# Feed-forward stage rebuilt behind a 16-head attention: weight rounding moved to middle heads, norms read from PSUM on ScalarE, rounding on VectorE alone

## The diff under test

The 20 weight-rounding steps move to heads 7, 9, 11 and 13, five to a head. The attention projection is written with tokens on the partitions (32 matmuls of 128x128 a chunk in place of 8 of 128x512 and a transpose), and the residual is added on TensorE through the identity; the down product does the same. Both norms take their statistics from PSUM on VectorE and are applied on ScalarE. The projection, norm and rounding of chunk 0 and the projection of chunk 1 are placed in the slots of the last head. GpSimd keeps the division and the last multiply of the hidden values; all four rounding steps are on VectorE. The diff, cut to its core:

```diff
-PEEL = 7
+QUANT_HEADS, QUANT_SLOTS = (7, 9, 11, 13), (3, 5, 8, 12, 17)
...
+        def quantise(v, n):
+            part, step = divmod(n, 10)
+            w = wraw[:, 0:6 * C] if part == 0 else wraw[:, 6 * C:6 * C + I]
+            if n == 0:
+                v.wait_ge(t_in, 16 * 7)
+            else:
+                v.wait_ge(wquant, n)
+            fp4_step(v, w, w, w, wb, 6 * C if part == 0 else I, step).then_inc(wquant, 1)
...
+        def attend(pe, c, first, end):
+            if first == 0:
+                if c:
+                    pe.wait_ge(xn_rd, c)
+                else:
+                    pe.wait_ge(mx_reduced, H * NM)
+            for k in range(first, end):
+                pe.wait_ge(tr_done, NC4 * k + c + 1)
+                for t in range(4):
+                    a = 512 * c + P * t
+                    pe.matmul(bank_a[:, P * t:P * t + P], ot(k)[:, a:a + P], wp_sb[:, k, :], start=(k == t == 0), stop=False,
+                              skip_group_check=True)
+            if end == H // 2:
+                if c == 0:
+                    pe.wait_ge(xbp_ready, 1)
+                for t in range(4):
+                    last = pe.matmul(bank_a[:, P * t:P * t + P], id32[:], xb[:, 4 * c + t, :], start=False, stop=True,
+                                     skip_group_check=True)
+                last.then_inc(att_ready, 1)
...
+        def gate_up(pe, c, t):
+            b = st[t % 2]
+            if t == 0:
+                pe.wait_ge(xqt_rd, c + 1)
+            if 4 * c + t < 2:
+                pe.wait_ge(exp_done, H * NG - 1 + t)
+            else:
+                pe.wait_ge(hid_rd, 4 * c + t - 1)
+            x = xqt[c % 2][:, P * t:P * t + P]
+            pe.matmul(b[:, 0:I], x, wgu[:, 0:I], start=True, stop=True)
+            pe.matmul(b[:, 512:512 + I], x, wgu[:, I:2 * I], start=True, stop=True).then_inc(gu_ps, 1)
...
+        def stats(v, x=None, z=None):
+            tiles = []
+            if x is not None:
+                v.wait_ge(att_ready, x + 1)
+                tiles += [(n, bank_a[:, P * n:P * n + P]) for n in range(4)]
+            if z is not None:
+                v.wait_ge(z_ps, z + 1)
+                tiles += [(4 + n, ov[:, P * n:P * n + P]) for n in range(4)]
+            for n, tokens in tiles:
+                last = v.bn_stats(bn[:, n, :], tokens)
+            link(v, last)
+            for n, _ in tiles:
+                last = v.bn_aggr(mv[:, n, :], bn[:, n, :])
+            link(v, last)
+            s = stat_tiles(x is not None, z is not None)
+            link(v, v.tensor_scalar(ve[:, s], mv[:, s, 1], EPS, None, ALU.add))
+            v.reciprocal(ve[:, s], ve[:, s]).then_inc(var_rd, 1)
...
+        def centre(v, b, xs, zs):
+            v.wait_ge(std_rd, b + 1)
+            s = stat_tiles(xs, zs)
+            v.scalar_tensor_tensor(shift[:, s], mv[:, s, 0], -1.0, rstd[:, s], ALU.mult, ALU.mult).then_inc(shift_rd, 1)
+        def norm_x(act, b, c):
+            act.wait_ge(shift_rd, b + 1)
+            for t in range(4):
+                last = act.activation(xb[:, 4 * c + t, :], bank_a[:, P * t:P * t + P], ACT.Identity, bias=shift[:, t:t + 1],
+                                      scale=rstd[:, t:t + 1])
+            last.then_inc(xn_rd, 1)
...
+        def quantise_x(v, c):
+            x1 = xb[:, 4 * c:4 * c + 4, :].rearrange("p t c -> p (t c)")
+            v.wait_ge(xn_rd, c + 1)
+            for step in range(4):
+                link(v, fp4_scale_step(v, x1, xmax[:], xscale[:], xinv, 4 * C, step))
+            link(v, fp4_divide(v, x1, xa, xinv, 4 * C))
+            for step in range(4):
+                link(v, fp4_round_step(v, xa, xbb, 4 * C, step))
+            if c:
+                v.wait_ge(xqt_ps, c)
+            fp4_multiply(v, xa, xq, xscale[:], 4 * C).then_inc(xq_rd, 1)
...
+        def round_hid(v, c, k):
+            v.wait_ge(ha_rd, 2 * c + k + 1)
+            for step in range(3):
+                link(v, fp4_round_step(v, tile_pair(qa, k), tile_pair(qb, k), NH, step))
+            fp4_round_step(v, tile_pair(qa, k), tile_pair(qb, k), NH, 3).then_inc(hr_rd, 1)
...
+        def project_down(pe, c):
+            if c:
+                pe.wait_ge(zn_rd, c)
+            else:
+                pe.wait_ge(norm_done, H * NCH)
+            for t in range(4):
+                pe.wait_ge(hqt_rd, 4 * c + t + 1)
+                for n in range(3):
+                    rows = min(P, I - P * n)
+                    pe.matmul(ov[:, P * t:P * t + P], hqt[0:rows, t, P * n:P * n + P], wd[0:rows, n, :],
+                              start=(t == n == 0), stop=False, skip_group_check=True)
+                last = pe.matmul(ov[:, P * t:P * t + P], id32[:], xb[:, 4 * c + t, :], start=False, stop=True,
+                                 skip_group_check=True)
+            last.then_inc(z_ps, 1)
+        def beside_heads(engine, eng, u):
+            h, s = divmod(u, NG)
+            if engine == "dve" and h in QUANT_HEADS and s in QUANT_SLOTS:
+                quantise(eng, len(QUANT_SLOTS) * QUANT_HEADS.index(h) + QUANT_SLOTS.index(s))
+            s = u - (H - 1) * NG
+            if engine == "pe":
+                if s in (3, 4, 5):
+                    turn_weights(eng, s - 3)
+                if 2 <= s <= 8:
+                    attend(eng, 0, s - 2, s - 1)
+                if s == 9:
+                    attend(eng, 0, 7, 8)
+                if s == 15:
+                    turn_x(eng, 0)
+                if 13 <= s <= 18:
+                    attend(eng, 1, s - 13, s - 12)
+                if s == 19:
+                    attend(eng, 1, 6, 8)
+                if s in (20, 21):
+                    gate_up(eng, 0, s - 20)
+                if s == 22:
+                    gate_up(eng, 0, 2)
+                    gate_up(eng, 0, 3)
+            elif engine == "act":
+                if s in (3, 4, 5):
+                    keep_weights(eng, s - 3)
+                if s == 10:
+                    root(eng, 0, True, False)
+                if s == 11:
+                    norm_x(eng, 0, 0)
+                if s == 15:
+                    keep_x(eng, 0)
+                if 20 <= s <= 21:
+                    silu(eng, 0, s - 20)
+                if s == 22:
+                    silu(eng, 0, 2)
+                    silu(eng, 0, 3)
+                    root(eng, 1, True, False)
+                    norm_x(eng, 1, 1)
+            elif engine == "dve":
+                if s == 10:
+                    stats(eng, x=0)
+                if s == 11:
+                    centre(eng, 0, True, False)
+                if s == 12:
+                    quantise_x(eng, 0)
+                if s == 20:
+                    stats(eng, x=1)
+                if s == 21:
+                    gated(eng, 0, 0)
+                    hid_scales(eng, 0, 0)
+                if s == 22:
+                    gated(eng, 0, 1)
+                    centre(eng, 1, True, False)
+                    hid_scales(eng, 0, 1)
...
-                pool.wait_ge(hround, 5 * c + 3)
-                for step in (2, 3):
-                    fp4_round_step(pool, tile_pair(qa, 1), tile_pair(qb, 1), NH, step).then_inc(hround_pool, 1)
-                    pool.wait_ge(hround_pool, 2 * c + step - 1)
                 for k in range(2):
-                    if k == 0:
-                        pool.wait_ge(hr_rd, c + 1)
+                    pool.wait_ge(hr_rd, 2 * c + k + 1)
                     if c:
-                        pool.wait_ge(hqt_ps, 2 * c)
+                        pool.wait_ge(hqt_ps, 4 * (c - 1) + 2 * k + 2)
...
+            for c in range(NC4):
                 if c:
+                    silu(act, c, 2)
+                    silu(act, c, 3)
+                if c + 1 < NC4:
+                    keep_x(act, c + 1)
+                    silu(act, c + 1, 0)
+                    silu(act, c + 1, 1)
+                keep_hid(act, c, 0)
+                keep_hid(act, c, 1)
+                root(act, c + 2, c + 2 < NC4, c > 0)
+                if c + 2 < NC4:
+                    norm_x(act, c + 2, c + 2)
+                if c:
+                    norm_z(act, c + 2, c - 1)
+                keep_hid(act, c, 2)
+                keep_hid(act, c, 3)
+            root(act, NC4 + 2, False, True)
+            norm_z(act, NC4 + 2, NC4 - 1)
...
+            for c in range(NC4):
                 if c:
+                    gate_up(pe, c, 2)
+                    gate_up(pe, c, 3)
+                if c + 2 < NC4:
+                    attend(pe, c + 2, 0, 4)
                 if c + 1 < NC4:
+                    turn_x(pe, c + 1)
+                    gate_up(pe, c + 1, 0)
+                    gate_up(pe, c + 1, 1)
+                if c + 2 < NC4:
+                    attend(pe, c + 2, 4, 8)
+                for t in range(4):
+                    turn_hid(pe, c, t)
+                project_down(pe, c)
...
+            for c in range(NC4):
+                if c:
+                    gated(v, c, 0)
```

(239 more changed lines are left out.)

116 lines of the change are left out of this document (11 added, 105 removed).

## What the kernel has to compute

```python
# x: (1, 2048, 128), 16 heads of 64, I = 352, blocks of 16 for the FP4 rounding
x = layernorm(x + attention(x) @ Wp + bp)        # causal, with a relative bias
def fp4_quant_dequant(x):                        # along the last dimension
    scale = maximum(max(abs(block)) / 6, 1e-12)
    return nearest_of_grid(block / scale) * scale
def fp4_linear(x, w):
    return fp4_quant_dequant(x) @ fp4_quant_dequant(w).T
h = silu(fp4_linear(x, w_gate)) * fp4_linear(x, w_up)      # (2048, 352)
x = layernorm(x + fp4_linear(h, w_down))
```

## The kernel as it stood

| | |
|---|---|
| median of three runs | 921.94 us |
| the profiled execution | 921.53 us, span 919.7 us |
| busy: PE, VectorE, ScalarE, GpSimd | 796.5, 739.5, 634.1, 658.1 us |
| chain that ended last | PE 63%, VectorE 27%, issue 6% |
| mean granted TensorE clock | 0.953 of full speed |

### Profiler output for the unedited kernel

One profiled execution on the slowest core, in us unless ns is written; L12 is line 12 of the kernel. 1 busy time (PEld: TensorE's weight loads), 2 busy tenths in 40 slices (PEclk: granted clock), 3 DMA queues, 4 the chain that ended last, 5 costly groups with the idle time before them and its releaser, 6 DMA issues.

```text
span 919.7 us, 27620 instructions
## 1 busy us (share of the span) xinstructions
PE 796.5 (87%) x11063; PEld 619.8 (67%) x11063; DVE 739.5 (80%) x1641; ACT 634.1 (69%) x814; POOL 658.1 (72%) x413
## 2 busy tenths in 40 slices
PE   3568999999999999999999999999999989777373
PEld 1337777777777777877777777777777777434242
DVE  4796888878888888888788878888888896588775
ACT  3346788787878787878788878877878877322220
POOL 3326788788878887888888787978797989224242
PEclk8699999999999999999999999999999999989766
DMA  8331122112212130213030303030303000000000
GB/s 250 93 91 30 40 60 59 40 48 51 72 27 66 33 86 14 77 22 96 3 91 7 97 3 96 2 97 1 97 2 94 2 1 2 1 0 1 12 12 23
DMA packets 65529, 43.72 MB, mean 48 GB/s; under 512 B 42652, under 2 KB 52860, under 8 KB 65404
## 3 DMA queue, kind: packets, MB, share of 16 engines
q1 hardware_dynamic: 64176, 41.35, 17.3%
q10 hardware_dynamic: 1228, 0.59, 0.2%
HBM read 7.16 MB, written 1.08 MB: 9 GB/s over the span
## 4 chain that ended last, share of the span: by engine, by line
PE 63%; DVE 27%; issue 6%; ACT 1%; SPq 1%; POOL 1%; DMA 0%; DVEq 0%; ACTq 0%; POOLq 0%
PE max_scores L405 11%; PE scoresT L439 9%; PE scoresT L440 9%; DVE max_parts L581 7%; PE out_acc L461 7%; PE out_acc L466 7%; PE out_acc L464 6%; PE misc L379 5%; DVE score_operands L506 3%; PE misc L389 2%; PE misc L425 2%; PE misc L474 2%; DVE qk_lo L568 2%; DVE probs L783 1%; DVE out_pair L602 1%
## 5 line engine op out<-in xcount | busy, mean ns | idle before, releaser
L562 POOL TENSOR_TENSOR probs_parts<-probs,probs_parts 128x1024 f16<-128x1024 f32 (+1 forms) x320 | 584.6, 1850 | 149.7 <-ACT probs_parts L541 149.7
L581 DVE TENSOR_REDUCE max_parts<-max_scores 128x1 f32<-128x512 f32 (+2 forms) x576 | 369.3, 656 | 61.7 <-PE max_scores L405 38.8
L534 ACT ACTIVATE probs<-scoresT 128x1024 f32<-128x1024 f32 (+1 forms) x320 | 286.3, 895 | 163.5 <-DVE scoresT L523 97.9
L541 ACT ACTIVATE probs_parts<-probs 128x1024 f16<-128x1024 f32 (+1 forms) x320 | 296.3, 926 | 0.0
L439 PE MATMUL scoresT<-score_operands 128*128 128x256 f16 (+1 forms) x1152 | 263.7, 268 | 5.6 <-DVE score_operands L506 3.5
L440 PE MATMUL scoresT<-score_operands 128*128 128x256 f16 (+1 forms) x1152 | 257.0, 268 | 0.0
L461 PE MATMUL out_acc<-v_head,probs_parts 128*128 128x65 f16 x2176 | 236.1, 193 | 7.3 <-DVE out_pair L602 3.1
L464 PE MATMUL out_acc<-v_head,probs_parts 128*128 128x65 f16 x2176 | 236.4, 193 | 0.0
L466 PE MATMUL out_acc<-v_head,probs_parts 128*128 128x64 f16 x2176 | 235.9, 195 | 0.0
L405 PE MATMUL max_scores<-score_operands 128*128 128x512 f16 (+3 forms) x640 | 215.5, 348 | 12.2 <-DVE max_parts L581 11.5
L461 PEld LDWEIGHTS out_acc<-v_head,probs_parts 128*128 128x128 f16 x2176 | 205.9, 98 | 25.2 <-issue 9.1
(11 more groups left out here) (155 smaller groups left out, 764.0 us busy)
## 6 DMA issues: line engine op xcount, KB each, us to landing
v_head<-v_then_out SPq DMA_DIRECT2D x16, 520.0 KB, 5.5
score_operands<-qk_hi SPq DMA_DIRECT2D x32, 256.0 KB, 3.3
score_operands<-qk_hi SPq DMA_DIRECT2D x64, 128.0 KB, 3.1
score_operands<-qk_lo SPq DMA_DIRECT2D x64, 128.0 KB, 3.0
probs<-band_scratch SPq DMA_DIRECT2D x1, 1152.0 KB, 7.4
probs_parts<-band_scratch SPq DMA_DIRECT2D x1, 1152.0 KB, 10.4
x_tokens<-in_L_attn_x_dram SPq DMA_DIRECT2D x4, 256.0 KB, 3.9
out_dram<-probs SPq DMA_DIRECT2D x4, 256.0 KB, 2.2
```

Source lines behind the costliest of these rows:

```text
L534: act.activation(pr[:, g % NR, 0:n], st[g % 2][:, 0:n], ACT.Exp, scale=exp_scale).then_inc(exp_done, 1)
L541: act.activation(ph[g % 4][:, 0:n], pr[:, g % NR, 0:n], ACT.Copy).then_inc(hi_done, 1)
L562: pool.tensor_tensor(pl[g % 4][:, 0:n], pr[:, g % NR, 0:n], ph[g % 4][:, 0:n], ALU.subtract).then_inc(lo_done, 1)
L581: v.tensor_reduce(dst, src, AX.X, ALU.max).then_inc(mx_reduced, 1)
```

## Forecast, written ahead of the run

TensorE was taken to bound the heads and VectorE the feed-forward stage. From 921.9 us, 34 come off and 16 come back (8 for weight rounding, 8 for waits and short matmuls): 904 us, range 888 to 920.

## Timing with the edit

Run time went up by 1.0%.

The changed kernel takes 930.0 us (median of four runs, 929.6 to 932.51) against 922.35 us before (median of four, 920.37 to 923.11). The measured ratio is 1.0102, with an interval of 1.0082 to 1.0122; that of these two medians is 1.0083. It is slower by about 1%, 8 to 9 us.

What follows compares the result with a forecast made beforehand.

Steps and rivals of the forecast that it cites:

- The heads are bound by TensorE, the stage behind them by VectorE: Heads: TensorE busy 19.68 of 20 us; feed-forward stage, some 130 us long: VectorE carries the chain, 17.33 of 20.
- 34 us leave the stage: Feed-forward stage behind the heads: work leaving VectorE, with drain and pipelining, was to take off 34 us.
- the residual adds: Stage behind the heads: 7 VectorE adds of 0.69 us go, 4.9 us.
- the scaling passes: 28 passes of 342 ns go from VectorE to ScalarE, 9.6 us, about 8 of it in the stage.
- the early work of chunk 0: Chunk 0's other work on x, its product and scales, moves from the stage into the last head, about 11 us.
- the rounding beside GpSimd: Stage: rounding adds double from 8 to 16 but take about 0.95 us, not 2.24: 15.2 against 17.9, 2.7 off.
- 7 for the pipelining: Stage behind the heads: drain and pipelining were to give about 7 us more.
- The weight rounding costs 8 us in the middle heads: About 25 us of VectorE weight rounding falls into heads with some 3 us free in 20; a third lost, 8 us.
- 8 us come back by waits at the statistics and for SiLU: 36 short projection matmuls a chunk, VectorE waits at statistics and product, and a clock falling to 0.59 cost 8 us.
- The work put into the last head is free there: Last head: chunk 0's early work moves in, about 11 us, with no cost for it there in the sum.
- The strongest way to the other side: Weight rounding delays TensorE in four heads by 25 us and in-order waits cost 15: about 928 us; slower 0.08.

## Review

### Why the prediction was wrong

The main cause of the slowdown: the rebuilt TensorE program puts a chunk's third and fourth gate and up products behind the down product of the chunk before, where the kernel before had them in front. VectorE, which needs them next, then waits. With that order alone turned round the changed kernel took 914.27 us instead of 930.0; with that order put into the kernel before (and ScalarE's to match), it took 940.13 us instead of 920.6.

The forecast missed in two places. By stretches of the span it had 8 us more in the middle heads, nothing in the last head and 26 us less in the stage behind (34 off, 8 back): 18 us less in all. Measured were 5.1 more, 17.1 more and 13.4 less: 8.8 us more. Of the 26.8 us between them 12.6 lie in the stage and 17.1 in the last head, less 2.9 in the middle.

1. *The heads are bound by TensorE, the stage behind them by VectorE.* Right for the kernel before. After the change no engine's work sets the length of that stage: of 118 us VectorE was busy 69.94 and TensorE 72.16.

2. *34 us leave the stage: the residual adds, the scaling passes, the early work of chunk 0, the rounding beside GpSimd, 7 for the pipelining.* About right as work, wrong as time. VectorE's busy time in the stage fell by 27.0 us (96.97 to 69.94), which is the sum of the terms without the 7 for pipelining. The 704-column add came out at 0.89 us, 0.95 was forecast; the other terms were not measured singly.

3. *The weight rounding costs 8 us in the middle heads.* It cost 5, and the term forgot the other side: without it the last head is shorter. With that move alone the kernel took 921.56 us against 920.37 before, no difference beyond the noise: 4.5 us more in the middle, 5.8 less in the last head.

4. *8 us come back by waits at the statistics and for SiLU.* This is the step that failed in the stage, mis-sized. The sum had VectorE idle 1 us longer there (8 more for waits, 7 less by pipelining); it was idle 13.0 us longer. Its wait for SiLU is 23.5 us instead of 12.3, and 5.5 us of waiting for the projection at the statistics are new; 3.6 us of waits for GpSimd are gone. With the products ahead of the down product the wait for SiLU is 8.5 us, and VectorE is idle 31.7 us in the stage, less than the 35.0 of the kernel before. So the order of the products is what the term missed. I had read the new loops engine by engine for what they do and did not compare the place of each product with the kernel before, though the diff shows it in the first lines of TensorE's loop. What stands ahead of the products is the down product itself, and through it the second norm on ScalarE, whose bank it needs. TensorE idles for that norm (4.82 us at 857 to 862) and goes on at a granted clock of 0.50 to 0.53, the lower level of 1.2 GHz most of the time, till 867 us.

5. *The work put into the last head is free there.* This step failed too: it was put at nothing. VectorE has time there, but by step 1 it is TensorE that bounds a head, and the early work gave TensorE a second projection, chunk 0's transposes and its four gate and up products, beside the first projection in its new form. The last head grew from 45.2 to 62.3 us, and from 39.4 if counted from the kernel with the weight rounding moved. 6.4 us of it are the rounding of chunk 0's x in one block: with that block spread over six slots the head takes 55.9 us and the kernel 925.41. The other 16.6 us of the 22.9 go with 13.8 us more of TensorE busy time (36.05 to 49.82, both at clock 1.00); that this work is their cause is argued, no run took it out alone. ScalarE also loads its function tables again for the root and for the exponential in mid-head. The Trainium skill, in "ScalarE: Activation LUTs", section "What ACT_TABLE_LOAD costs", gives about 1283 ns for such a load, and the trace agrees: 1.28 us each, at 768.68 and 770.20 us. The same section adds about 1380 ns of drain, which this trace does not show: the root and the exponential start 0.01 us after their loads. The placement still pays, since with all the early work put behind the head the kernel took 943.32 us.

6. *The strongest way to the other side.* It named in-order waits of 15 us as one of two conditions, at 928 us. The waits were about that large; the other condition, TensorE delayed in the middle heads by the whole 25 us, did not hold (5.1). What took its place was the longer last head, so the figure of 928, near the measured 930, is near it partly by luck. At 8% this outcome was priced far too low.

With the products ahead of the down product and the rounding of chunk 0 spread, the kernel takes 909.7 us, inside the range that was given. That does not bear the sum out term by term: the last head is some 11 us longer than before where nothing was forecast, and the stage behind it 29.6 us shorter where 26 was.

### What to carry to other kernels

When a diff rewrites an engine's program, list the order of its instructions before and after and ask, for the engine that carries the chain, what it needs next and what now stands ahead of that: moving two gate and up products past one down product was worth 16 to 20 us here, more than half of the 27 us of VectorE work that the change removed. Busy time taken off the bounding engine shortens a pipeline only as far as the others deliver in time. Work moved into the idle time of one engine has to be priced on the engine that bounds that stretch: here VectorE had room in the last head, and TensorE did not. And a block put into one slot of a full in-order loop holds up what stands behind it: ten operations in a row held up the next bias add, and with it ScalarE for 5.86 us and then GpSimd; spread over six slots they cost 4.6 us less.

### What the runs showed of the hardware

A VectorE add of 704 columns, with two inputs, takes 891 ns with GpSimd idle and took 2241 ns beside GpSimd adds of the same size. Operations with one input stretch too: in the rounding of the hidden values the VectorE step at L985 takes 0.53 us alone and 1.59 us where a GpSimd multiply of 1.60 us starts just ahead of it, 1.06 us lost. Two 512-column steps in the last head took 2.00 and 2.23 us, instead of 0.43, while GpSimd ran two operations from 776.57 to 781.03 us. The Trainium skill, in "SBUF — State Buffer", section "SBUF: two separate sides", describes an exclusive lock of a port pair that VectorE and GpSimd share, held for a whole instruction; these rows agree with it.

```profile
818.52 0.53 DVE L985 TENSOR_SCALAR score_operands<-score_operands 128x704 f32<-128x704 f32 x1
...
821.37 1.59 DVE L985 TENSOR_SCALAR score_operands<-score_operands 128x704 f32<-128x704 f32 x1
```

```profile
820.98 1.60 POOL L989 TENSOR_TENSOR score_operands<-score_operands,x_channels 128x704 f32<-128x704 f32 x1 [8.93 <-DVE score_operands L986]
```

```profile
776.57 4.46 POOL L566 TENSOR_TENSOR probs_parts<-probs,probs_parts 128x896 f16<-128x896 f32 x2 [1.02 <-ACT probs_parts L545]
```
